# A GNN kernel's final merge of the two edge halves: computed for one gathered row, with the other nodes divided and added in five parts

## The edit

In the setup the row number of the node in both halves is worked out (a product with `gates`, a sum over partitions by a matmul with ones, a sum over tiles), and written to `end_mid`. In the end GpSimd first gathers this one row to all partitions (`brow_mid`), then the 25 tiles, in five parts of 6, 6, 5, 4 and 4. VectorE merges `arow` and `brow_mid` on 64 columns, divides, and adds the result to all of `xs` under `gates`. Each part is then divided, multiplied with 1 - `gates` and added.

```diff
--- before.py
+++ after.py
@@ -151,6 +151,7 @@
         zrow1 = sb("zrow1", [1, 192])
         midn = sb("midn", [128, 1], i32)
         is_mid = cnt
+        end_mid = midn
         midn_f = sb("midn_f", [128, 1])
         midl = sb("midl", [128, 1], i32)
         keep = sb("keep", [128, 2, BATCH], u8)
@@ -213,6 +214,7 @@
         Rn = O[:, 512:2048].rearrange("p (g t w) -> p g t w", g=3, t=4)
         rel = SC.rearrange("p h e -> p (h e)")[:, 0:EC]
         Zt = rows[:]
+        ones_sq = sq.rearrange("p t d -> p (t d)")[:, 0:128]
         zeros = acc.rearrange("p t d -> p (t d)")[:, 0:1024]
 
         found = O[:, 0:EC]
@@ -273,6 +275,7 @@
         nn = carve(2 * GROUP).rearrange("p (h e) -> p h e", h=2)
 
         rows192 = Z[:, 0:NT * 192]
+        brow_mid = Z[:, 4864:4864 + 192]
         arow = sb("arow", [128, 192])
         assert max(setup_top, top[0]) <= NT * NCOL // 4
 
@@ -497,6 +500,7 @@
         third_of = (0, 0, 0, 1, 1, 2, 2)
         sixths = [(4 * i, 4) for i in range(5)] + [(20, 5)]
         sixth_of = (0, 1, 2, 3, 4, 5, 5)
+        fifths = [(0, 6), (6, 6), (12, 5), (17, 4), (21, 4)]
         chain56 = [("rst", 0), ("rst", 1)] + [x for g in range(NG) for x in ([("rst", g + 2)] if g + 2 < NG else []) + [("w123", g)]]
         at56 = {x: NG + i + 1 for i, x in enumerate(chain56)}
 
@@ -708,11 +712,11 @@
             for s in range(2):
                 sp.wait_ge(out_done[0][s], 16 * (2 * TURNS + 1))
             sp.dma_start(arow[0:NP, :], S192[HALF - 1].partition_broadcast(NP)).then_inc(zeroed, 16)
-            for k, (t0, m) in enumerate(thirds):
+            for k, (t0, m) in enumerate(fifths):
                 part = slice(t0, t0 + m)
                 sp.wait_ge(fin_ready, k + 1)
                 sp.dma_start(node_view(out, part), xs[0:NP, part]).then_inc(fin_w, 16)
-            sp.wait_ge(fin_w, 48)
+            sp.wait_ge(fin_w, 80)
 
 
         @block.gpsimd
@@ -775,7 +779,10 @@
                 if p == 6:
                     pool.wait_ge(src_w, 48)
                 dst_rows = all_rows_of(p)
-                for k, (t0, m) in enumerate(sixths if p == 5 else thirds):
+                if p == 6:
+                    nc.gpsimd.indirect_dma_start(brow_mid, None, STATES[p], bass.IndirectOffsetOnAxis(end_mid[:], 0)
+                                                 ).then_inc(node_rows[0][5], 16)
+                for k, (t0, m) in enumerate({5: sixths, 6: fifths}.get(p, thirds)):
                     for t in range(t0, t0 + m):
                         nc.gpsimd.indirect_dma_start(dst_rows[:, t, :], None, STATES[p],
                                                      bass.IndirectOffsetOnAxis(end_i[:, t:t + 1], 0)
@@ -824,6 +831,8 @@
 
             pe.wait_ge(dwprep, 2)
             nc.tensor.matmul(PS[:, 4, 0:2], Cm[:], bdc[:], start=True, stop=True).then_inc(dwpe, 1)
+            pe.wait_ge(dwprep, 4)
+            nc.tensor.matmul(PS[:, 5, 0:NT], ones_sq[0:NP], nt_a[0:NP, :], start=True, stop=True).then_inc(dwpe, 1)
 
             def forward(p, b, s, gather_count):
 
@@ -1428,10 +1437,9 @@
             store6(b0 + NB - 2, NB - 2, 0, TURNS - 1)
             store6(b0 + NB - 1, NB - 1, 1, TURNS - 1)
 
-            for k, (t0, m) in enumerate(thirds):
-                act.wait_ge(merge_ready, k + 1)
-                for a in (h, acc):
-                    nc.scalar.activation(a[0:NP, t0:t0 + m], a[0:NP, t0:t0 + m], ACT.Exp).then_inc(merge_exp, 1)
+            act.wait_ge(merge_ready, 1)
+            for a in (h, acc):
+                nc.scalar.activation(a[0:NP, 0], a[0:NP, 0], ACT.Exp).then_inc(merge_exp, 1)
 
             for s in range(2):
                 act.wait_ge(out_done[0][s], 16 * (TURNS * 2 + 1))
@@ -1654,12 +1662,16 @@
             link(TS(gates[0:NP], nid[0:NP], midn_f[0:NP], None, ALU.is_equal))
             link(TS(nt_a[0:NP], endn[0:NP], float(HALF), None, ALU.is_gt))
             link(TT(gates[0:NP], gates[0:NP], nt_a[0:NP], ALU.mult))
+            v.memset(ones_sq, 1.0)
+            link(TT(nt_a[0:NP], gates[0:NP], endn[0:NP], ALU.mult))
+            v.engine_nop().then_inc(dwprep, 1)
 
             link(TS(nt_b[0:NP], endn[0:NP], -1.0 - EP, None, ALU.add))
             link(TT(nt_b[0:NP], nt_b[0:NP], valid[0:NP], ALU.mult))
             link(TS(nt_b[0:NP], nt_b[0:NP], float(EP), None, ALU.add))
             link(v.tensor_copy(end_i[0:NP], nt_b[0:NP]))
 
+            dve.wait_ge(dwpe, 2)
             link(TS(nt_a[0:NP], nid[0:NP], float(EP), None, ALU.add))
             link(TT(nt_b[0:NP], endn[0:NP], cnt[0:NP], ALU.subtract))
             link(TT(nt_b[0:NP], nt_b[0:NP], nt_a[0:NP], ALU.subtract))
@@ -1670,6 +1682,9 @@
             link(v.tensor_copy(start_i[0:NP], nt_b[0:NP]))
             link(v.tensor_copy(midn_f[:], midn[:]))
             link(TS(is_mid[0:NP], nid[0:NP], midn_f[0:NP], None, ALU.is_equal))
+            link(v.tensor_reduce(midn_f[:], PS[:, 5, 0:NT], AX.X, ALU.add))
+            link(TS(midn_f[:], midn_f[:], -1.0, 0.0, ALU.add, ALU.max))
+            link(v.tensor_copy(end_mid[:], midn_f[:]))
             link(TT(dinv1[0:NP], sdegs[0:NP, :, 2], valid[0:NP], ALU.mult))
             link(TS(dinv1s[0:NP], dinv1[0:NP], COUNT_SCALE, None, ALU.mult))
 
@@ -1831,7 +1846,7 @@
                 elif p == 5:
                     dve.wait_ge(node_rows[0][k], 16 * sixths[k][1])
                 else:
-                    dve.wait_ge(node_rows[0][k], 16 * (sixths[k][1] + thirds[k][1]))
+                    dve.wait_ge(node_rows[0][k], 16 * (sixths[k][1] + fifths[k][1]))
 
             def table_part_done(kd, g, count):
 
@@ -2110,31 +2125,36 @@
                     dve.wait_ge(ev_ready, i + 3)
                     v.tensor_tensor_scan(nn[:, s, :], gap, ev, nn[:, 1 - s, GROUP - 1:GROUP],
                                          ALU.mult, ALU.add).then_inc(sums_ready, 1)
+            X = xs[0:NP]
+            link(TS(nt_a[0:NP], gates[0:NP], -1.0, 1.0, ALU.mult, ALU.add))
             dve.wait_ge(zeroed, 16 * (TURNS + 1))
-            for k, (t0, m) in enumerate(thirds):
+            dve.wait_ge(node_rows[0][5], 16 * (sixths[5][1] + 1))
+            mA, sA, nA = (arow[0:NP, 64 * q:64 * q + 64] for q in range(3))
+            mB, sB, nB = (brow_mid[0:NP, 64 * q:64 * q + 64] for q in range(3))
+            H, C, Q = h[0:NP, 0], acc[0:NP, 0], h[0:NP, 1]
+            link(TT(Q, mA, mB, ALU.max))
+            link(TT(H, mB, Q, ALU.subtract))
+            TT(C, mA, Q, ALU.subtract).then_inc(merge_ready, 1)
+            dve.wait_ge(merge_exp, 2)
+            link(TT(sB, sB, H, ALU.mult))
+            link(TT(nB, nB, H, ALU.mult))
+            link(TT(Q, sA, C, ALU.mult))
+            link(TT(sB, sB, Q, ALU.add))
+            link(TT(Q, nA, C, ALU.mult))
+            link(TT(nB, nB, Q, ALU.add))
+            link(v.reciprocal(sB, sB))
+            link(TT(nB, nB, sB, ALU.mult))
+            link(TT(sq[0:NP], nB.unsqueeze(1).to_broadcast([NP, NT, D]), bc(gates[0:NP], D), ALU.mult))
+            link(TT(X, X, sq[0:NP], ALU.add))
+            for k, (t0, m) in enumerate(fifths):
                 node_rows_in(6, k)
                 part = slice(t0, t0 + m)
                 R = rows_of(6)[:, part]
-                mB, sB, nB = R[:, :, 0:64], R[:, :, 64:128], R[:, :, 128:192]
-                A = arow[0:NP].unsqueeze(1).to_broadcast([NP, m, 192])
-                H, C, Q, X = h[0:NP, part], acc[0:NP, part], sq[0:NP, part], xs[0:NP, part]
-
-                link(TS(nt_a[0:NP, part], gates[0:NP, part], -1.0, BIG, ALU.add, ALU.mult))
-                link(TT(C, A[:, :, 0:64], bc(gates[0:NP, part], D), ALU.mult))
-                link(TT(C, C, bc(nt_a[0:NP, part], D), ALU.add))
-                link(TT(Q, mB, C, ALU.max))
-                link(TT(H, mB, Q, ALU.subtract))
-                TT(C, C, Q, ALU.subtract).then_inc(merge_ready, 1)
-                dve.wait_ge(merge_exp, 2 * k + 2)
-                link(TT(sB, sB, H, ALU.mult))
-                link(TT(nB, nB, H, ALU.mult))
-                link(TT(Q, C, A[:, :, 64:128], ALU.mult))
-                link(TT(sB, sB, Q, ALU.add))
-                link(TT(Q, C, A[:, :, 128:192], ALU.mult))
-                link(TT(nB, nB, Q, ALU.add))
-                link(v.reciprocal(sB, sB))
-                link(TT(nB, nB, sB, ALU.mult))
-                TT(X, X, nB, ALU.add).then_inc(fin_ready, 1)
+                sR, nR = R[:, :, 64:128], R[:, :, 128:192]
+                link(v.reciprocal(sR, sR))
+                link(TT(nR, nR, sR, ALU.mult))
+                link(TT(nR, nR, bc(nt_a[0:NP, part], D), ALU.mult))
+                TT(X[:, part], X[:, part], nR, ALU.add).then_inc(fin_ready, 1)
 
 
 # ---- launch ----
```

## The program it belongs to

```python
logits = w1[target] - w2[source] + d
seg_max = jax.ops.segment_max(logits, target, num_segments=m)
e = jnp.exp(logits - seg_max[target])
denom = jax.ops.segment_sum(e, target, num_segments=m)
a = e / denom[target]
out = jax.ops.segment_sum(a * (w3[source] + d), target, num_segments=m)
...
x = x + _L3_gnn_ref(...)
```

## Baseline

| | |
|---|---|
| time, median of 3 runs | 4259.57 us (4254.6 to 4260.45) |
| profiled execution | 4257.52 us, span 4255.7 us |
| mean granted TensorE clock | 0.830 |
| busy share of the span | PE 76%, VectorE 73%, GpSimd 67%, ScalarE 45% |
| DMA | 424.58 MB, mean 100 GB/s |

### Its profile

One profiled execution on the slowest core, in us unless ns is written; L12 is line 12 of the kernel. 1 busy time (PEld: TensorE's weight loads), 2 busy tenths in 40 slices (PEclk: granted clock), 3 DMA queues, 4 the chain that ended last, 5 costly groups with the idle time before them and its releaser, 6 DMA issues. The chain is left out here.

```text
span 4255.7 us, 80759 instructions
## 1 busy us (share of the span) xinstructions
PE 3228.7 (76%) x23698; PEld 2376.3 (56%) x23698; DVE 3092.3 (73%) x7770; ACT 1897.5 (45%) x2386; POOL 2862.1 (67%) x2975
## 2 busy tenths in 40 slices
PE   0577777777777877878696999999867777777772
PEld 0455555554444544544396888788745555555551
DVE  8666666665777777777745888787638888888886
ACT  0477777776666666666560111111123333333331
POOL 5577777774777777777301777777667777777773
PEclk9988898888676576576598999999958888898886
DMA  3333333332222222222100333333326666666662
GB/s 70 85 96 100 97 99 100 100 99 74 63 64 64 64 65 64 66 64 64 40 1 19 87 86 88 86 87 87 77 76 187 183 191 181 189 186 187 186 184 81
DMA packets 416410, 424.58 MB, mean 100 GB/s; under 512 B 234790, under 2 KB 311382, under 8 KB 416228
## 3 DMA queue, kind: packets, MB, share of 16 engines
q0 software_dynamic: 95344, 172.96, 17.5%
q1 hardware_dynamic: 251648, 121.98, 10.7%
q10 hardware_dynamic: 69364, 128.95, 8.3%
HBM read 258.87 MB, written 164.74 MB: 100 GB/s over the span
## 5 line engine op out<-in xcount | busy, mean ns | idle before, releaser
L767 POOL DMA_INDIRECT Rg<-table,idx x2058 | 1989.1, 967 | 976.7 <-issue 952.2
L924 PE MATMUL PS<-Rg 128*64 128x40 f32 x6272 | 486.3, 266 | 174.1 <-DMA Rg<-table,idx 95.1
L924 PEld LDWEIGHTS PS<-Rg 128*64 128x64 f32 x6272 | 463.2, 177 | 229.4 <-issue 229.4
L767 POOL DMA_INDIRECT Z<-table128a,idx x392 | 369.9, 944 | 148.6 <-issue 139.3
L858 PE MATMUL PS<-rows,Z 125*128 125x192 bf16 x4900 | 431.0, 249 | 36.3 <-DVE Z L2026 36.3
L767 POOL DMA_INDIRECT Z<-table,idx x392 | 369.9, 944 | 119.5 <-issue 108.5
L858 PEld LDWEIGHTS PS<-rows,Z 125*128 125x128 bf16 x4900 | 407.9, 99 | 57.9 <-issue 56.8
L2026 DVE TENSOR_SCALAR Z<-Z,nidc 125x512 bf16<-125x512 f16 x1225 | 377.5, 377 | 0.9 <-DMA Z<-src_of_pe_chunks 0.9
L882 PE MATMUL PS<-Rg,hot_p 128*125 128x300 bf16 x784 | 235.4, 420 | 161.3 <-DVE Rg L1680 159.2
L1696 DVE TENSOR_TENSOR_SCAN Rg<-keep,Rg,PS 64x1024 f32<-64x1024 uint8 x98 | 229.2, 2339 | 151.4 <-PE PS L844 147.1
L934 PEld LDWEIGHTS PS<-Z 125*128 125x128 bf16 x2450 | 226.9, 103 | 188.9 <-issue 185.5
(11 more groups left out here) (319 smaller groups left out, 6438.3 us busy)
## 6 DMA issues: line engine op xcount, KB each, us to landing
states<-Z ACTq DMA_DIRECT2D x98, 768.0 KB
Rg<-table,idx POOLq DMA_INDIRECT x2058
w_at_starts<-acc SPq DMA_DIRECT2D x49, 512.0 KB
encoded_attr<-Rg ACTq DMA_DIRECT2D x98, 256.0 KB
states<-Rg ACTq DMA_DIRECT2D x98, 256.0 KB
Z<-w_at_starts SPq DMA_DIRECT2D x196, 128.0 KB
Z<-encoded_attr SPq DMA_DIRECT2D x98, 256.0 KB
keep<-keep_flags SPq DMA_DIRECT2D x98, 128.0 KB
```

The source lines that it names most:

```text
L767: nc.gpsimd.indirect_dma_start(ring[:, s, to, 0:w], None, table, bass.IndirectOffsetOnAxis(idx[:, s, k:k + 1], 0)).then_inc(gathered[kd][s ...
L924: last = nc.tensor.matmul(PS[half, s, 0:WB], rows_k, hotd[:, s, q, k, :], start=(k == 0), stop=(k == 7), skip_group_check=True)
```

## Timing with the edit

The changed kernel takes 4233.38 us, the median of 4 runs (4231.28 to 4233.97), against 4257.09 us of 4 runs of the kernel before (4251.24 to 4260.45). The medians lie 23.7 us apart.

A forecast was written before the change was run, and what follows sets the result against it. The prediction took the gathers to set the end after the change: 4222.8 (last gather) + 2.5 (contention) + 2.6 (landing) + 3.1 (last part) + 4.0 (store) = 4235.0 us of span; it forecast 4239 us, range 4233 to 4246.

The forecast's parts named there:

- VectorE set the end before, not the gathers: End, kernel before: from 4208.01 VectorE alone sets the end, 43.7 us of merge, then 4.0 us for the last store.
- The five short parts take 18.6 us: End, VectorE: one reciprocal and three products or sums per part, estimated at 4.3, 4.3, 3.7, 3.1 and 3.1 us.
- The merge of the one row is hidden behind the first gathers: End, VectorE: about 3 us plus two operations of 1.8 us each, over near 4200, before the first six tiles land.
- The gathers set the end after: End, changed kernel: VectorE eats parts faster than they come; tile 24 starts 30.0 us after tile 0, plus contention losses.
- What the gathers lose beside VectorE's products, 2.5 us allowed: End, GpSimd: gathers beside VectorE's products take 1.67 instead of 0.95 us; 2.5 us allowed in all.
- Last landing 2.6 us, last store 4.0 us: End: the last tile lands 2.6 us later; after the last part's 3.1 us the store takes 4.0 us.
- The setup costs nothing: Setup: additions of about 1.5 us fall ahead of a 12.73 us idle stretch ending with a transfer, and cost nothing.
- A disturbance of the passes, some 28 us, as the way to a slower kernel: Passes: the setup's new wait and moved code disturb their 4000 us by 0.7%, giving 4267 us; chance of slower 0.02.
- The sum: End of the kernel: 4222.8 + 2.5 + 2.6 + 3.1 + 4.0 = 4235.0 us, against a span of 4255.7.

The follow-up runs named there:

- the last experiment: The changed kernel without the two operations over 1600 columns, on another chip: one run, 4224.83 us, beside one run of the kernel before, 4255.53 us.
- run 13: Not a run number: 13 counts gathers in the slower run, the changed kernel with the extra gather made twice, 4264.16 us.

## Looking back

### Why the prediction was right

The main cause of the gain is the work taken out of VectorE's merge of the tiles. The parts went from 43.7 us in one piece to 18.7 us, 25 us less, of which 3.8 us had been VectorE's waits for ScalarE's exponentials. It counts until the gathers set the end, so 20.5 of the 25 us were gained. The changed kernel is 23.7 us faster (ratio 0.9946, interval 0.9932 to 0.9960). With the short work kept in the old three parts, the stretch from the first gather of the end to VectorE's last operation took 42.90 us, against 61.93 us before and 41.38 us in the changed kernel, and the ratio was 0.9942 (0.9915 to 0.9968). With the old work cut into the new five parts it took 60.65 us, ratio 0.9984 (0.9965 to 1.0002). So 19.0 of the 20.5 us of this stretch come with the shorter work alone, 1.3 us with the finer parts alone.

- **VectorE set the end before, not the gathers.** Right. The old merge waited once for tiles and then ran 43.7 us without another wait for them, while the last gather had started 27 us before its end.
- **The five short parts take 18.6 us.** Right: 4.34, 4.33, 3.73, 3.13 and 3.13 us, 18.7 in all, as scaled by columns from the reciprocals and products of before. (The rounded terms of the prediction add up to 18.5.)
- **The merge of the one row is hidden behind the first gathers.** Right for its own time: it took 7.3 us against 6.6, its row landed 3.9 us after the start of its gather and not 2.6, and it was done 2.55 us ahead of the first six tiles. But it is not free, as its two wide operations slow the gathers (below).
- **The gathers set the end after.** Right, and tried from both sides: 5.1 us of spare reciprocals on VectorE did not lengthen the stretch (40.43 us), and one spare gather lengthened it by 1.16 us (42.54 us), nearly its step of 1.25. The first of these came out 0.95 us shorter than the changed kernel, so by its length alone one trace is good to about 1 us; the start of the last gather, 1.19 us later with the spare one, is the surer sign.
- **What the gathers lose beside VectorE's products, 2.5 us allowed.** The last tile's gather started 32.07 us after the first tile's instead of 30.0, so 2.1 us. Most of it, 1.8 us, is lost beside the two operations over 1600 columns. Without them the two gathers took their plain 0.95 us, and the stretch took 39.66 us. The Trainium skill, GPSIMD Engine Reference, section Specifications, says that GpSimd shares its SBUF interfaces with VectorE and contends with VectorE instructions that have two SBUF inputs. The traces agree in part: gathers beside the two wide operations took 2.15 and 1.55 us, and those inside a reciprocal 0.95; but before the change one gather wholly beside two-input products of 768 columns took 0.95 us as well, while four others beside such products took 1.67 to 1.69.
- **Last landing 2.6 us, last store 4.0 us.** Both off a little, in opposite ways: 3.15 and 3.04 us. The prediction had taken the store from a last part of five tiles, and the new one has four: 3.97 and 3.99 us in the two kernels whose last part has five, 3.00 to 3.04 in the five whose last part has four. The former make three stores in all and the latter five, so the size is the likely reason and not a shown one.
- **The setup costs nothing.** Right: 0.86 us more of VectorE there (I had said 1.5), taken from an idle stretch of 12.73 us that became 11.82.
- **A disturbance of the passes, some 28 us, as the way to a slower kernel.** It did not come: the first gather of the end started at 4187.68 us against 4189.80 before.
- **The sum.** From the first gather to the end I had 45.2 us, and 44.4 were measured; the errors of the terms partly cancel. The other 2.1 us by which the profiled run is shorter lie ahead of the first gather. The same passes differ by far more from run to run of one kernel, so no run here shows that they belong to the change. The sum of 4235.0 us is a span, and the time of a profiled run is 1.8 us above its span; the forecast of 4239 us lay another 2.2 us above that, for which the prediction gives no term, and the measured 4233.38 us went the other way. The range of 4233 to 4246 held it by 0.4 us only, and that is luck: the last landing and the last store were each off by more than this, and the time ahead of the end moves by far more. The mechanism is what was right.

### What to carry to other kernels

When one engine consumes what another fetches, find out which of the two ends last, by whether the consumer still waits ahead of each part. Before, it waited once and then no more, so work taken away was gained, but only until the gathers became the limit (20.5 of 25 us), and finer parts alone gained almost nothing. After, it waits ahead of all five, so what counts is one gather more or less (1.2 us) and every operation that slows the gathers (1.8 us for the two wide ones), even one that is itself hidden. A general computation that only one row needs is worth doing once, ahead of the data that all the others need.

### What the runs showed of the hardware that I had not expected

The larger part of what the change itself adds to the end is neither the extra gather's step (1.2 us) nor the merge's time, but two hidden operations that stretch two gathers (1.8 us).

The first gather's successor starts 3.01 us after it, with 2.07 us of "issue" between them, and all later ones follow at 1.25 us. The gap stays with the second gather, whichever that is: in the kernel that makes the extra gather twice it stood ahead of the spare one (2.06 us), and the next followed 0.30 us behind. So the extra gather costs the plain step and no second gap.

The time ahead of the last gathers varies much between runs of the same code. On the chip on which all but the last experiment ran, 15 runs of the kernel before spread from 4251.78 to 4282.74 us. In the profiled runs the pass of the third layer (from the add to `xs` that closes the second layer to the first add of gathered maxima) took 788.2 us before the change and 794.1 us after it, but 816.6 us in the kernel that makes the extra gather twice, whose code does not differ there. The windows of the first and the last of these, 2350 to 3030 us (window and its length, busy us of PE, PE weight loads, VectorE, ScalarE and GpSimd with their instructions, granted clock, DMA share, GB/s). The kernel before:

```profile
2350.00:3030.00 680.00, 652.27 (x6293) 556.34 (x6294) 549.16 (x1214) 95.68 (x180) 512.15 (x540) 0.98 0.37 87
```

The kernel with the spare gather:

```profile
2350.00:3030.00 680.00, 637.21 (x6054) 539.95 (x6052) 524.95 (x1170) 92.69 (x174) 516.96 (x520) 0.96 0.34 84
```

Fewer of the same instructions ran in the same time, at a mean granted clock of 0.96 instead of 0.98, so most of the time at the upper level of 2.4 GHz in both. GpSimd issues gathers here almost without a pause: its busy time and 0.30 us for each gather make 674 of the 680 us before, and 673 in the other. It sets the pace, and a mean gather took 0.95 us in the one and 0.99 us in the other. The gathers of the pass (count: shortest, median and longest in ns, first and last start in us), the kernel before and the one with the spare gather:

```profile
L767 POOL DMA_INDIRECT Rg<-table,idx x579: 940/944/1240, 2320.9 to 3053.1; - x193
L771 POOL DMA_INDIRECT Rg<-table,idx x577: 938/944/3256, 2321.0 to 3079.8; - x193
```

A few gathers are held for three times their length. Two lines of the slower run:

```profile
2749.54 3.48 DVE L2043 TENSOR_SCALAR Z<-Z,nidc 125x512 bf16<-125x512 f16 x13
2750.00 3.14 POOL L771 DMA_INDIRECT Rg<-table,idx  x1 [0.30 <-issue]
```

In the slower run 13 gathers took 3.0 to 3.3 us; what they took beyond 0.945 us is 28.5 us, and the pass was 28.4 us longer than before the change. In the seven traces together 0, 0, 0, 3, 5, 12 and 13 gathers of the pass took 2.8 to 3.3 us, and the pass took 785.6, 785.8, 788.2, 794.1, 796.5, 810.7 and 816.6 us in that order. All 33 started 0.3 to 0.5 us after a row of 12 or 13 such operations on VectorE had begun and ended 0.12 us after the row's end. So most of the drift of this pass is gathers held by VectorE. What decides it is open, as 37 other gathers that started at the same distance took 1.12 us or less. For a change of 20 us in a kernel of 4250 the stretch from the first gather to VectorE's last operation is therefore the better measure than the total of one run.
